# One sequence's first layer norm moved back in the order, and matrix products of constants added on TensorE

## The chip, the cores and the metric

The kernel runs on all 8 cores of one Trainium2 chip. Each core takes two of the 16 sequences and does the whole computation for them; the cores exchange nothing. The metric is the device time in microseconds of the slowest core.

## The reference

Four blocks run one after the other on x of shape (16, 256, 128), each behind a layer norm without weights:

```python
x = x + 0.5 * _L0_ffn_ref(_layernorm(x), ...)   # 16 experts of width 88, the two best of a softmax
x = x + _L0_attn_ref(_layernorm(x), ...)        # a state-space mixer with a convolution of 4 taps
x = x + 0.5 * _L0_ffn_ref(_layernorm(x), ...)   # the same experts again
x = x + 0.5 * _L1_ffn_ref(_layernorm(x), ...)   # 8 experts of width 256, two of them, and a shared one
x = x + _L1_attn_ref(_layernorm(x), ...)        # causal attention, 16 heads of 8
x = x + 0.5 * _L1_ffn_ref(_layernorm(x), ...)
```

An expert is `silu(x W1) * (x W3)` times W2, scaled by its gate.

## The kernel before, in words

A core holds its two sequences (q = 0 and 1) in SBUF as four tiles of 128 tokens by 128 features (`x`). Each layer works on one sequence and then on the other, so that one sequence's layer runs beside the next layer of the other. Matrix products are made from float16 parts: a weight or an activation is split into a high part (made on ScalarE) and a low part (VectorE or GpSimd), and three products high-high, high-low and low-high are summed in PSUM.

Every engine has its own queue of instructions, served in order. A queue is written by several generators ("tracks"): each yields a number from the table `AT` ahead of its instructions, and `interleave` merges the tracks by these numbers. The numbers are planned times of a schedule; at run time only their order matters, and engines wait for each other by semaphores. Numbers of the table lie below the trace's times, by about 13 us in the second half.

The norm of 256 rows (an entry of `BOUNDS`, index k; k = 0 is the first layer for q = 0, k = 1 for q = 1) takes these steps, each with its list in `AT`: `stats` (VectorE: mean and variance, lines 969 to 978, after `wait_x`, which for the first layer waits for the DMA of x), `rstd` (GpSimd: the power, line 628), `shift` (VectorE, line 992), `xn` (ScalarE, line 787), `T` (TensorE: transposes, line 1330), `xhi` (ScalarE, line 794) and `xlo` (VectorE, line 1002). `rows_shifted` waits for the power, `rows_normalised` for the shift, and so on.

In the first layer the order also holds the splitting of the first expert weights: `whi` (ScalarE, line 748, waits for a DMA) and `wlo` (VectorE, line 929), six chunks each; then for each step g of two expert tiles the gate product `A` and the up product `U` (TensorE, line 1370), the activation (ScalarE, line 810), the products of VectorE (lines 1090 and 1109), and `down` (TensorE, line 1423). Routing is on VectorE from line 1013 on; the gates are split on GpSimd (lines 650 to 653), transposed (TensorE, line 1360), copied (ScalarE, line 801) and spread over the experts' columns by a product (line 1405). The mixer's weights are prepared by `tap` products (line 1445). The weights of the other experts are loaded by SyncE once all six low parts are done.

In attention, `project` (line 1316), `spread` (lines 1552 and 1558), score products `first` and `second` (lines 1533 and 1537; the mask is a product of identity and mask, 512 columns), maxima (VectorE, line 1270), exponents (ScalarE, lines 898 and 900), their low part (GpSimd line 725 or VectorE line 1290) and products with the values (`pv`, line 1642) run for q = 0 and then for q = 1, beside the experts' steps of the other sequence.

`FILL_START` is 1: behind the first transposes one product of the identity with x is made into a bank (`idle_bank`) that nobody reads.

Of the kernel before, what the change touches and what calls it, by code (L numbers as in the profile page):

```python
# [24 lines left out]
NSEQ = BATCH // CORES  # L25
P = 128
SEQ = 256
TOK = NSEQ * SEQ
NT = TOK // P
ST = SEQ // P  # L30
# [9 lines left out]
EXPERT_TABLE = {kind: 3 * (k + 1) for kind, k in EXPERT_ROW.items()}  # L40


FILL_START = 1


HEADS, HD, STATE, TAPS = 4, 64, 64, 4
# [18 lines left out]
PER_STAGE = {"F0": (TILES["F0"] + 1) // 2, "F1": E1 + 1}  # L65
# [21 lines left out]
def interleave(*tracks):  # L87


    heads = [[at, k] for k, t in enumerate(tracks) if (at := next(t, None)) is not None]  # L90
    while heads:
        heads.sort()
        at, k = heads[0]
        later = next(tracks[k], None)
        if later is None:
            heads.pop(0)
        else:
            assert later >= at, (k, at, later)
            heads[0][0] = later


def build(nc, io):
    ctx = ExitStack()
    with ctx:
# [234 lines left out]
        def pair_wait(eng, q, name, done):  # L339
# [18 lines left out]
            "latelo": [39.62, 46.32, 48.01, 52.32, 54.01, 56.73, 60.74, 64.33, 66.61],  # L358
            "weights_hi": [32.0],
            "weights_lo": [33.1],  # L360
            "stats": [4.9, 6.51, 37.13, 61.76, 68.17, 88.62, 98.98, 114.15, 133.46, 161.63, 181.29, 211.41],
            "rstd": [6.51, 7.64, 38.27, 63.01, 69.3, 89.76, 100.12, 115.61, 134.68, 163.34, 182.42, 212.54],
            "shift": [7.51, 9.01, 39.48, 64.33, 70.39, 90.51, 100.87, 116.36, 135.43, 164.1, 184.57, 213.55],
            "xn": [7.78, 9.48, 39.96, 64.6, 70.66, 90.84, 101.14, 116.91, 136.22, 164.58, 184.83, 214.16],
            "T": [8.71, 11.13, 40.89, 65.53, 71.77, 91.77, 102.06, 120.51, 137.19, 165.51, 185.9, 215.09],
            "xhi": [9.21, 12.84, 41.76, 66.06, 73.26, 92.38, 103.96, 121.01, 138.02, 168.12, 186.52, 215.59],
            "xlo": [9.64, 17.92, 42.64, 66.49, 73.77, 92.81, 105.03, 121.52, 138.94, 168.55, 186.95, 216.02],
            "logits": [10.32, 18.7, 74.44, 93.28, 106.94, 124.72, 192.47, 218.23],
# [120 lines left out]
        DVE_PLO = [q * NU + n for q in range(NSEQ) for n in (2, 5)]  # L489
        DVE_PHI = []  # L490

        BY_TANH = [10, 11, 42, 43, 44, 45, 46]

        def f0_steps(g):
# [816 lines left out]
        def _(pe):  # L1311
# [5 lines left out]
                return ins  # L1317

            pe.wait_ge(zeroed, FILLS)
            pe.wait_ge(ident_loaded, 16)  # L1320

            def rows():
                for k, (kind, layer, q) in enumerate(BOUNDS):
                    yield AT["T"][k]
                    pe.wait_ge(S["r_xn_ready"], k + 1)
                    misc_wait(pe, ("rows", k), 0)
                    if k == A_ROWS[1]:
                        pe.wait_ge(S["e_h_ready"], 1 + max(g for g, st in enumerate(STEPS) if st.layer == 3))
                    for n, t in enumerate(seq_tiles(q)):
                        ins = nc.tensor.transpose(misc_of(("rows", k))[:, n * P:(n + 1) * P], xn[:, t, :], ident[:, :])  # L1330
                    ins.then_inc(S["r_xnT_ready"], 1)
                    if k == 0:
                        for _ in range(FILL_START):
                            nc.tensor.matmul(idle_bank[:, 0:SEQ], ident[:, :], x[:, 0:ST, :].rearrange("p t d -> p (t d)"), start=True, stop=True)

            def logits():
                for s, (kind, layer, q) in enumerate(STAGES):
                    yield AT["logits"][s]
                    e = {"F0": E0, "F1": E1}[kind]
                    if kind == "F0" or s == 2 * NSEQ:  # L1340
                        pe.wait_ge(router_lo, 1 if kind == "F0" else 2)
                    misc_wait(pe, ("rows", BOUNDS.index(STAGES[s])), 1)
                    misc_wait(pe, ("logits", s), 0)
                    for t in range(ST):
                        tok = slice(q * SEQ + t * P, q * SEQ + (t + 1) * P)
                        for n, (p, r) in enumerate(PASSES):
                            ins = nc.tensor.matmul(misc_of(("logits", s))[:, t * e:(t + 1) * e], xs[p][:, tok], wrs[kind][:, r, :],
                                                   start=t == 0 and n == 0, stop=n == 2, skip_group_check=True)
                    ins.then_inc(S["e_logits_ready"], 1)

            def gates_transposed():
                for s, (kind, layer, q) in enumerate(STAGES):
                    if kind == "F0":
                        yield AT["gatesT"][s]
                        if s == 0:
                            pe.wait_ge(router_loaded, ALL_ROUTER)
                        pe.wait_ge(S["e_parts"], s + 1)
                        misc_wait(pe, ("gatesT", s), 0)
                        for n, t in enumerate(seq_tiles(q)):
                            ins = nc.tensor.transpose(bTb[:, n * P:(n + 1) * P], gparts[:, t, :], identb[:, :])  # L1360
                        ins.then_inc(S["e_gatesT_ready"], 1)
# [265 lines left out]
            def weighted(q):  # L1627
# [24 lines left out]
                for t in range(ST):  # L1652
                    ins = nc.tensor.matmul(misc_bank[:, SEQ + t * P:SEQ + (t + 1) * P], oTa[:, t * P:(t + 1) * P], wo[:, :], start=True, stop=True)
                ins.then_inc(S["ya_ready"], 1)

            both = range(NSEQ)
            interleave(rows(), logits(), gates_transposed(), experts_gate(), experts_up(), gates_spread(), experts_down(), mixer(),
                       *(values(q) for q in both), *(attention(q) for q in both), *(weighted(q) for q in both))


# [92 lines left out]
```

## Time and profile before

| | us |
|---|---|
| three runs | 262.62, 261.6, 262.22 |
| their median | 262.22 |
| the profiled execution, its own time | 262.05 |
| its span, first to last instruction, slowest core (4) | 260.0 |
| spans of the eight cores | 257.5 to 260.0 |
| busy: PE, DVE, ACT, POOL | 217.4, 178.2, 150.9, 134.4 |

PE is TensorE, DVE VectorE, ACT ScalarE, POOL GpSimd, SP SyncE. Times in the profile are us from the span's start; in a timeline the first number is the start, the second the time (from the first start to the last end of a merged row), and brackets tell how long the engine stood idle before and what it waited for. PEclk is the clock that the chip granted to TensorE as a share of 2.4 GHz; 0.5 is 1.2 GHz.

### The profile page before, as it was taken

How to read it: one execution, taken by the hardware profiler on the slowest of the kernel's cores; microseconds unless marked ns; L12 is line 12 of the kernel's file. 1: busy time of each engine (PE TensorE's matmuls, PEld its weight loads, DVE VectorE, ACT ScalarE, POOL GpSimd, SP SyncE). 2: the span in 40 equal slices, each digit the busy share in tenths (PEclk: the TensorE clock that was granted, in tenths of full speed). 3: DMA queues.
4: the chain of work that ended last, by engine and by line, in shares of the span. 5: the costliest groups of instructions: out<-in, count | busy, mean ns of one | idle time of the engine just before them, and what ended most of it. 6: DMA issues, size and time to landing. Idle time of an engine off the chain costs nothing.

```text
span 260.0 us, 6356 instructions; the slowest of 8 cores (257.5 to 260.0 us)
## 1 busy us (share of the span) xinstructions
PE 217.4 (84%) x2398; PEld 170.9 (66%) x2398; DVE 178.2 (69%) x536; ACT 150.9 (58%) x258; POOL 134.4 (52%) x148
## 2 busy tenths in 40 slices
PE   0082999999769969979999999885976999999993
PEld 0061767797547748749898788553653477888892
DVE  2246795758648786887867867983167768877753
ACT  3164544899956735546575466258802399965460
POOL 3112534699896226537667463326601067975562
PEclk9998599999959999999999999999579599999999
DMA  5996549300000002200000000000000000000000
GB/s 134 292 349 149 160 146 275 127 0 4 1 0 3 0 0 73 92 3 0 4 4 0 3 3 0 3 0 4 0 3 0 3 0 4 3 4 3 20 3 20
DMA packets 7021, 12.27 MB, mean 47 GB/s; under 512 B 2256, under 2 KB 5072, under 8 KB 6480
## 3 DMA queue, kind: packets, MB, share of 16 engines
q1 hardware_dynamic: 6128, 10.48, 12.9%
q10 hardware_dynamic: 864, 1.40, 2.2%
q8 instruction: 19, 0.31, 0.5%
q14 instruction: 10, 0.08, 0.1%
HBM read 11.61 MB, written 0.26 MB: 46 GB/s over the span
## 4 chain that ended last, share of the span: by engine, by line
PE 48%; DVE 23%; ACT 10%; issue 9%; DMA 3%; DVEq 3%; POOL 2%; SPq 1%; ACTq 0%; POOLq 0%
PE set L1370 20%; PE bO L1423 10%; DVE stage_mem L1270 4%; DMA x<-x_dram 3%; DVE work_mem L1090 3%; PE set L1445 3%; DVEq L918 2%; PE set L1316 2%; DVE x L1138 2%; PE set L1558 2%; PE set L1533 2%; PE set L1405 1%; PE set L1537 1%; ACT work_mem L810 1%; DVE work_mem L1109 1%
## 5 line engine op out<-in xcount | busy, mean ns | idle before, releaser
L660 POOL TENSOR_TENSOR work_mem<-work_mem 128x512 f16<-128x512 f32 (+1 forms) x60 | 68.0, 1137 | 51.0 <-ACT work_mem L819 50.5
L819 ACT ACTIVATE work_mem<-work_mem 128x512 f16<-128x512 f32 (+1 forms) x60 | 36.7, 616 | 31.8 <-DVE work_mem L1090 24.5
L810 ACT ACTIVATE work_mem<-set 128x512 f32<-128x512 f32 (+1 forms) x60 | 34.6, 576 | 23.1 <-PE set L1370 17.6
L1090 DVE TENSOR_TENSOR work_mem<-work_mem,set 128x512 f32<-128x512 f32 (+1 forms) x53 | 35.6, 671 | 15.0 <-PE set L1370 7.5
L1423 PE MATMUL bO<-w2F1hi,work_mem 128*128 128x128 f16 x288 | 27.9, 219 | 1.5 <-DVE x L1138 1.4
L725 POOL TENSOR_TENSOR seq_mem<-work_mem,seq_mem 128x1024 f16<-128x1024 f32 x8 | 17.0, 2130 | 19.6 <-ACT seq_mem L900 19.6
L628 POOL TENSOR_TENSOR rstd<-vpe,neghalf 128x2 f32<-128x2 f32 x12 | 8.8, 732 | 27.2 <-DVE vpe L978 27.2
L1423 PEld LDWEIGHTS bO<-w2F1hi,work_mem 128*128 128x128 f16 x288 | 19.9, 98 | 3.2 <-DVE x L1138 2.1
L1138 DVE SCALAR_TENSOR_TENSOR x<-bO,rgate,x 128x128 f32<-128x128 f32 x64 | 19.3, 344 | 2.5 <-PE bO L1423 2.2
L1109 DVE TENSOR_TENSOR work_mem<-work_mem,set 128x512 f32<-128x512 f32 (+1 forms) x24 | 15.3, 639 | 4.1 <-PE set L1405 3.2
L787 ACT ACTIVATE xn<-x,shift,rstd 128x128 f32<-128x128 f32 x24 | 10.5, 484 | 12.6 <-DVE shift L992 12.6
L1330 PE MATMUL bT<-ident,xn 128*128 128x128 f32 x20 | 4.9, 334 | 14.4 <-ACT xn L787 14.3
L1423 PE MATMUL bO<-w2F0hi,work_mem 128*128 128x128 f16 x176 | 16.4, 219 | 0.7 <-POOL work_mem L660 0.6
L1370 PE MATMUL set<-xhi,w1uF1hi 128*128 128x256 f16 x72 | 14.1, 277 | 1.4 <-DVE work_mem L1090 1.1
L1270 DVE TENSOR_REDUCE stage_mem<-set 128x8 f32<-128x1024 f32 x12 | 14.4, 1218 | 0.7 <-PE set L1537 0.5
L898 ACT ACTIVATE work_mem<-set 128x1024 f32<-128x1024 f32 x12 | 12.4, 1030 | 3.9 <-PE set L1537 3.9
L1370 PE MATMUL set<-xhi,w1gF1hi 128*128 128x256 f16 x72 | 14.0, 277 | 0.1
L1370 PE MATMUL set<-xlo,w1gF1hi 128*128 128x256 f16 x72 | 14.0, 277 | 0.0
L1370 PE MATMUL set<-xhi,w1gF1lo 128*128 128x256 f16 x72 | 14.0, 277 | 0.0
L1423 PE MATMUL bO<-w2F1lo,work_mem 128*128 128x128 f16 x144 | 13.9, 219 | 0.0
L1370 PE MATMUL set<-xhi,w1uF1lo 128*128 128x256 f16 x72 | 13.8, 274 | 0.0
L1370 PE MATMUL set<-xlo,w1uF1hi 128*128 128x256 f16 x72 | 13.7, 273 | 0.0
(259 smaller groups left out, 572.2 us busy)
## 6 DMA issues: line engine op xcount, KB each, us to landing
conv_mem<-convw_dram SPq DMA_DIRECT2D x1, 2304.0 KB, 16.0
stage_mem<-w1g_dram SPq DMA_DIRECT2D x1, 1152.0 KB, 7.5
stage_mem<-w1u_dram SPq DMA_DIRECT2D x1, 1152.0 KB, 11.8
stage_mem<-w_dram SPq DMA_DIRECT2D x1, 1152.0 KB, 14.1
conv_mem<-spreadm_dram SPq DMA_DIRECT2D x1, 512.0 KB, 4.2
stage_mem<-w1g_dram SPq DMA_DIRECT2D x1, 448.0 KB, 11.6
stage_mem<-w_dram ACTq DMA_DIRECT2D x1, 448.0 KB, 12.4
stage_mem<-w1u_dram SPq DMA_DIRECT2D x1, 448.0 KB, 12.5
```

What stands on the lines that cost most here:

```text
L660: pool.tensor_tensor(ehh[1][:, g % HHDEEP, 0:w], eh[:, g % HDEEP, 0:w], ehh[0][:, g % HHDEEP, 0:w], ALU.subtract)\
L725: pool.tensor_tensor(plo[:, n % PRING, :], pt[:, n % PTRING, :], phi[:, n % PRING, :], ALU.subtract).then_inc(S["plo_pool"], 1)
L787: ins = act.activation(xn[:, t, :], x[:, t, :], ACT.Identity, scale=rstd[:, t:t + 1], bias=shift[:, t:t + 1])
L810: act.activation(eact[:, g % 2, 0:st.width], gate_bank[:, 0:st.width], func, scale=scale).then_inc(S["e_act_ready"], 1)
L819: act.activation(ehh[0][:, g % HHDEEP, 0:w], eh[:, g % HDEEP, 0:w], ACT.Copy).then_inc(S["e_hhi_ready"], 1)
L898: act.activation(pt[:, n % PTRING, :], src, ACT.Exp, scale=AD ** -0.5)
L1090: return dve.tensor_tensor(dst, act_of(g), up, ALU.mult)
L1109: dve.tensor_tensor(dst, act_of(g), spread_gates[:, 0:st.width], ALU.mult).then_inc(S["e_h_ready"], 1)
L1138: ins = dve.scalar_tensor_tensor(row, down_half[:, t * P:(t + 1) * P], rgate[:, st.stage, t, e:e + 1], row, ALU.mult, ALU.add)
L1270: dve.tensor_reduce(dst, pair_of(q, name)[:, :].rearrange("p (h k) -> p h k", k=P), AX, ALU.max, negate=True)\
L1370: ins = nc.tensor.matmul(dst[:, half * SEQ:(half + 1) * SEQ], W[name, st.kind][p][:, t * P:(t + 1) * P], xs[r][:, tok], start=n == 0 and h ...
L1423: ins = nc.tensor.matmul(down_half[:, t * P:(t + 1) * P], ehh[p][:, g % HHDEEP, half * SEQ + t * P:half * SEQ + (t + 1) * P], W["w2", st.k ...
```

## The change

On the second sequence's first norm (k = 1) five numbers of the order grow: statistics 6.51 to 9.9, power 7.64 to 10.9, shift 9.01 to 11.3, norm 9.48 to 11.9, transposes 11.13 to 12.6. They now stand behind the first sequence's low part (9.64).

On TensorE the one product behind the first transposes goes. In its place come 16 products of 512 columns of zeros (`gT`, set to zero at the start) ahead of the wait for the identity matrix, 24 more at four places of the start (`IDLE_EARLY`), and 41 products of identity and mask, 512 columns each, at eleven places between the numbers 151.9 and 185.9 (`IDLE_LATE`), into the gate bank, which no step uses there. Nobody reads any of these results.

```diff
-FILL_START = 1
+FILL_START = 16
...
-            "stats": [4.9, 6.51, 37.13, ...
-            "rstd": [6.51, 7.64, 38.27, ...
-            "shift": [7.51, 9.01, 39.48, ...
-            "xn": [7.78, 9.48, 39.96, ...
-            "T": [8.71, 11.13, 40.89, ...
+            "stats": [4.9, 9.9, 37.13, ...
+            "rstd": [6.51, 10.9, 38.27, ...
+            "shift": [7.51, 11.3, 39.48, ...
+            "xn": [7.78, 11.9, 39.96, ...
+            "T": [8.71, 12.6, 40.89, ...
...
+        IDLE_EARLY = [(8.708, 2), (11.383, 6), (12.603, 4), (14.198, 12)]
+        IDLE_LATE = [(151.948, 2), (153.348, 3), (158.883, 7), (163.443, 2), (165.518, 2), (169.563, 3), (173.723, 9), (179.463, 4),
+                     (181.808, 3), (183.558, 4), (185.908, 2)]
...
             pe.wait_ge(zeroed, FILLS)
+
+            def zero_products(n):
+
+                for _ in range(n):
+                    nc.tensor.matmul(idle_bank[:, :], gT[:, 0:P], gT[:, :], start=True, stop=True)
+
+            zero_products(FILL_START)
             pe.wait_ge(ident_loaded, 16)
+
+            def idle_early():
+                for at, n in IDLE_EARLY:
+                    yield at
+                    zero_products(n)
+
+            def idle_late():
+
+                for at, n in IDLE_LATE:
+                    yield at
+                    wait_gate_bank(pe, NSEQ * (PER_STAGE["F0"] * 2 + PER_STAGE["F1"]))
+                    for _ in range(n):
+                        nc.tensor.matmul(gate_bank, identb[:, :], maskq[:, :], start=True, stop=True)
...
-                    if k == 0:
-                        for _ in range(FILL_START):
-                            nc.tensor.matmul(idle_bank[:, 0:SEQ], ident[:, :], x[:, 0:ST, :].rearrange("p t d -> p (t d)"), start=True, stop=True)
...
-            interleave(rows(), logits(), gates_transposed(), ...
+            interleave(idle_early(), idle_late(), rows(), logits(), gates_transposed(), ...
```

## Rows read from the trace of the kernel before

**Rows 1.** The page: busy tenths of PE and granted clock, 40 slices.
```profile
PE   0082999999769969979999999885976999999993
...
PEclk9998599999959999999999999999579599999999
```

**Rows 2.** Timeline of DVE, 8 to 42 and 162 to 222 us.
```profile
11.32 0.49 DVE L969 BATCH_NORM_STATS2 stats<-x 128x6 f32<-128x128 f32 x2 [4.71 <-DMA x<-x_dram]
...
16.67 0.19 DVE L1013 TENSOR_SCALAR rlg<-bT 128x32 f32<-128x32 f32 x1 [1.44 <-PE bT L1347]
...
19.25 1.09 DVE L929 SCALAR_TENSOR_TENSOR w1gF0lo<-stage_mem,w1gF0hi 128x896 f16<-128x896 f32 x1
...
32.39 1.29 DVE L929 SCALAR_TENSOR_TENSOR w2F0lo<-stage_mem,w2F0hi 128x896 f16<-128x896 f32 x1
...
209.34 0.69 DVE L1089 SCALAR_TENSOR_TENSOR work_mem<-work_mem,set 128x512 f32<-128x512 f32 x1 [1.22 <-PE set L1370]
```

**Rows 3.** Timeline of POOL, 0 to 42 us.
```profile
6.16 1.01 POOL L628 TENSOR_TENSOR rstd<-vpe,neghalf 128x2 f32<-128x2 f32 x1 [3.97 <-DVE vpe L978]
```

**Rows 4.** Timeline of ACT, 8 to 42 and 162 to 222 us.
```profile
12.67 0.88 ACT L787 ACTIVATE xn<-x,shift,rstd 128x128 f32<-128x128 f32 x2 [4.72 <-DVE shift L992]
...
17.02 0.94 ACT L748 ACTIVATE w1gF0hi<-stage_mem 128x896 f16<-128x896 f32 x1
...
178.44 0.88 ACT L787 ACTIVATE xn<-x,shift,rstd 128x128 f32<-128x128 f32 x2 [0.83 <-DVE shift L992]
```

**Rows 5.** Timeline of PE, 0 to 36 us.
```profile
13.69 0.66 PE L1330 MATMUL bT<-ident,xn 128*128 128x128 f32 x2 [13.69 <-ACT xn L787]
...
24.59 0.37 PE L1360 MATMUL bT<-identb,gparts 128*128 128x128 bf16 x2 [3.36 <-issue]
25.52 0.59 PE L1405 MATMUL set<-gT,sel 128*128 128x256 bf16 x2 [0.56 <-ACT gT L801]
...
34.18 2.10 PE L1445 MATMUL set<-conv_mem,win 128*128 128x384 f32 x6
```

**Rows 6.** Stretches: busy us (instructions) of PE, PEld, DVE, ACT, POOL, then clock, DMA.
```profile
174.50:181.30 6.80, 4.13 (x93) 3.04 (x92) 2.39 (x14) 5.29 (x8) 5.34 (x4) 1.00 0.02 4
181.40:188.20 6.80, 6.80 (x74) 4.24 (x73) 1.49 (x3) 5.88 (x8) 4.21 (x2) 0.50 0.00 0
...
191.60:195.00 3.40, 3.35 (x37) 2.70 (x38) 1.29 (x3) 0.00 (x0) 0.00 (x0) 0.51 0.00 0
...
201.90:208.70 6.80, 6.66 (x46) 3.27 (x44) 4.78 (x6) 2.37 (x6) 0.00 (x0) 0.50 0.01 2
...
24.40:31.20 6.80, 6.06 (x35) 4.09 (x36) 4.00 (x11) 2.94 (x6) 2.93 (x4) 0.50 0.59 165
```

**Rows 7.** Timeline of SP's queue: DMA issues, 0 to 40 us.
```profile
1.75 0.42 SPq L562 DMA_DIRECT2D ident<-ident_dram  x1
...
2.70 0.47 SPq L566 DMA_DIRECT2D stage_mem<-w1g_dram  x1
```

**Rows 8.** DMA issues: KB each, us from issue to landing.
```profile
stage_mem<-w1g_dram SPq DMA_DIRECT2D x1, 448.0 KB, 11.6
...
ident<-ident_dram SPq DMA_DIRECT2D x1, 64.0 KB, 7.2
```

**Rows 9.** Timeline of PE, 160 to 212 us.
```profile
174.21 0.61 PE L1533 MATMUL set<-maskk,identb 128*128 128x512 bf16 x2 [0.27 <-ACT seq_mem L900]
...
179.37 0.44 PE L1330 MATMUL set<-ident,xn 128*128 128x128 f32 x2 [1.28 <-ACT xn L787]
...
191.65 0.79 PE L1642 MATMUL bT<-va,seq_mem 128*128 128x9 f16 x24 [1.95 <-DVE seq_mem L1290]
```

**Rows 10.** The chain that ended last, 160 to 222 us: start, us, what.
```profile
185.38 2.69 PE set L1316 x12
...
193.30 1.71 PE set L1558 x8
...
203.27 0.60 PE set L1537 x6
```

More of the change, by code:

```diff
@@ L360, in build @@
             "weights_lo": [33.1],
[L361 to L365, printed above, removed]
+            "stats": [4.9, 9.9, 37.13, 61.76, 68.17, 88.62, 98.98, 114.15, 133.46, 161.63, 181.29, 211.41],
+            "rstd": [6.51, 10.9, 38.27, 63.01, 69.3, 89.76, 100.12, 115.61, 134.68, 163.34, 182.42, 212.54],
+            "shift": [7.51, 11.3, 39.48, 64.33, 70.39, 90.51, 100.87, 116.36, 135.43, 164.1, 184.57, 213.55],
+            "xn": [7.78, 11.9, 39.96, 64.6, 70.66, 90.84, 101.14, 116.91, 136.22, 164.58, 184.83, 214.16],
+            "T": [8.71, 12.6, 40.89, 65.53, 71.77, 91.77, 102.06, 120.51, 137.19, 165.51, 185.9, 215.09],
             "xhi": [9.21, 12.84, 41.76, 66.06, 73.26, 92.38, 103.96, 121.01, 138.02, 168.12, 186.52, 215.59],
@@ L1656, in _ @@
             both = range(NSEQ)
-            interleave(rows(), logits(), gates_transposed(), experts_gate(), experts_up(), gates_spread(), experts_down(), mixer(),
+            interleave(idle_early(), idle_late(), rows(), logits(), gates_transposed(), experts_gate(), experts_up(), gates_spread(), experts_down(), mixer(),
                        *(values(q) for q in both), *(attention(q) for q in both), *(weighted(q) for q in both))
```

## Prediction, made before the changed kernel had run

> **What bounds the kernel now.** I read the 40 slices first: TensorE (PE) is busy at 9 tenths or more in most of the span, idle for two slices at the start, and its granted clock falls below 9 tenths in four places, from about 20 to 33 us, at 72, from 182 to 195 and at 201 us [rows 1]. So PE is the bound in most stages, and two kinds of time are open to the change: the start, where PE has no work, and the stretches in which PE works at 1.2 instead of 2.4 GHz. The timelines of the single engines say what the start waits for. VectorE (DVE) stands still for 4.71 us until 11.32, for the rows of the second sequence [rows 2]. Behind that wait in its queue stands the shift of the first sequence's norm, although GpSimd's power for it was done at 6.16 + 1.01 = 7.17 [rows 3]. ScalarE (ACT) then takes the norm at 12.67 [rows 4] and PE starts at 13.69 [rows 5]. This is an order problem, not a landing problem: only the second sequence's rows are late. The stretches show the clock: full from 174.5 to 181.3, where PE was busy only 4.13 of 6.80 us, and half right after it, and half again from 201.9 to 208.7; at the start half from 24.4 to 31.2, after a gap of 3.36 us [rows 5, 6].
>
> **Part 1, the statistics and norm of the second sequence moved back.** Nothing is added or removed; five entries of the order change, on DVE (statistics, shift), GpSimd (power), ACT (norm) and PE (transposes). I follow the first sequence. Shift at 7.2 (after 7.17), norm of two tiles 0.88 from about 7.9 on, so done near 8.8 [rows 3, 4]. PE's identity matrix was issued at 1.75 and takes 7.2, so lands at 8.95 [rows 7, 8]; this is the next bound, and it covers the 16 products now put ahead of it. With two more products (0.44) the transposes come at about 9.4, 4.3 earlier than 13.69 [rows 5]. The first step's products follow, and its logits are there at about 11.3. DVE has the moved statistics ahead of the routing: it waits there for the landing at 11.3, works about 1.1 us, and begins routing near 12.4, where it was 16.67 [rows 2]: this new wait costs 1 us and still leaves 4.3.
>
> The gain is then cut by a landing. The high part of the second chunk of gate weights needs a transfer issued at 2.70 that takes 11.6: 14.3 [rows 7, 8]. ACT has it ahead of the moved norm, of the second step's activation and of the rest, so these queue until 14.3; the copy takes 0.94, to 15.25 [rows 4]. DVE's low part waits for that, 1.09 us, to 16.35 [rows 2]; DVE's own work (2.58 us from routing to that place, plus the moved shift) would bring it there at about the same 15.2. In the profile this low part ended at 20.34 and the transposes of the gates came 4.25 later, at 24.59, through the rest of routing and GpSimd's split [rows 2, 5]. So they can come at 20.6: 4.0 earlier. PE has 4 + 12 products on its way there: after the second sequence's transposes (norm 15.2 to 16.1, transposes to 16.6) they take 16 x 0.22 = 3.5 (the price is derived under part 2), to 20.1, then the third step's gate product 0.65. So 20.75, a loss of 0.15: they fit, but without slack. The gates' spread then starts near 21.7 instead of 25.52, 3.85 earlier [rows 5].
>
> From there to the first tap product the profile has 34.18 - 25.52 = 8.66 us, of which 5.7 at half clock [rows 5, 6]. With products in every longer gap I expect the clock to stay full. PE's share would shrink by 2.85, but DVE's gated products, low parts and second routing then come last (its last low part of these weights ends at 33.68 now [rows 2]); adding its instructions in their order gives 7.0 us for the stretch. Gain 1.65, so the tap products start at 28.7, 5.5 earlier. From there PE runs without a gap to the end of the first stage, so 5.5 arrives there. Later loads don't undo it: the late expert weights are issued when that last low part is done, which itself moves by 5. Bounds of this part: 3.85 if only the order pays, 6.7 if PE's whole half-rate saving does (3.85 + 2.85). I take 5.5.
>
> **Part 2, 41 products of constants in the first attention stages.** Price of one: at half clock a product of 256 columns costs 2.69 / 12 = 0.22 [rows 10]; these have 512 columns, so they cost as much at full clock and 0.44 at half. Where they stand, by the order numbers:
> - Seven ahead of the second score product of the transposed kind, which waited only 0.27 at 174.21 [rows 9]. They take 1.5, so it comes 1.2 later, and its exponent on ACT too. ACT had 0.83 idle ahead of the second sequence's norm at 178.44 [rows 4], so 0.4 goes on.
> - Two and two around 177 and 180, in gaps (1.28 at 179.37 [rows 9]): nothing. Two and three at 167 and 168.5: PE waits for DVE's maxima there, nothing.
> - Three ahead of the second projection: this waits for ACT to free its bank until 185.3 anyway, and the work before it gets shorter by more than 0.65 at full clock: hidden.
> - Nine ahead of the last probability product, 2.0 in a gap of 1.95 [rows 9]: 0.1.
> - Four, three and four between 196.6 and 201, each in a gap about as long; two ahead of the scores at 203: 0.2 together.
>
> What they buy is the clock. Projection: 12 products, 2.69 now, 1.3 at full clock, gain 1.35 [rows 10]. From 191.65 on the spread of the projection (1.71 for 8 products now, 0.87 then [rows 10]) and its neighbours gain 1.4. From 203.27 to the first hidden product at 209.34 [rows 2, 10] PE holds the chain with 5.9 us of work at half clock; at full clock 2.95 less, of which DVE's maxima give back about 0.2. Sum 1.35 + 1.4 + 2.75 - 0.4 - 0.1 - 0.2 = 4.8. After that DVE and ACT, all moved alike, carry it to the end. Bounds: above, half of the busy time in the three stretches at half clock, (6.8 + 3.35 + 6.66) / 2 = 8.4 if all of it were on the path [rows 6]; below, a loss (third rival).
>
> Beside this a page of the Trainium skill speaks against part 2: TensorE: Matmul & The Clock Gate, section Why this matters for your kernels, ties drops in mid-kernel to long idle gaps between bursts. By that rule the late drops, which have no gap longer than 1.28 or 1.95 us ahead of them [rows 9], would not come from idleness. The trace disagrees as far as it goes: the clock fell after a stretch with many short gaps.
>
> **Sum.** Against the profiled execution's own 262.05 (span 260.0 and 2.05 around it; the median of the runs shown is 262.22): 262.05 - 5.5 - 4.8 = 251.75, so 251.8.
>
> **The rivals.**
> 1. *The first late drop stays.* The stretch up to 181.3 gets few products (four of them, 0.85 us). If the clock is half until the projection, the three products ahead of it cost 3 x 0.44 = 1.3 on the path and the projection gains nothing: part 2 gives 4.8 - 1.35 - 1.3 = 2.15 or some more, so 254. For it: PE is busy 4.13 of 6.80 there, too little now [rows 6]. Against: the moved score product and the seven fall into it too.
> 2. *Part 1 gives only the order's 3.85, or part 2 only breaks even.* The first: 262.05 - 3.85 - 4.8 = 253.4. For it: landings of the start set the pace. The second: 262.05 - 5.5 = 256.5.
> 3. *Slower: products of constants do not hold the clock.* Then each of the 41 costs 0.44 in a queue that is served in order. At the seven: 3.1 less 0.27 and 0.83, 2.0; three ahead of the projection 1.3; nine 4.0 in 1.95, 2.0; the 11 after them 4.8, about half of it in gaps, 2.4; two 0.9. Sum 8.6. With part 1 that is 262.05 - 5.5 + 8.6 = 265.2; if the zero products at the start don't count either, the 16 ahead of the gates' transposes take 7.0 instead of 3.5, part 1 is all but gone, and it is 270. The point from which it decides: the granted clock from 177 to 209 again at half as in rows 6. Against: in the profile mask and identity products, constants too, stand in stretches that go back to full clock. By the rule of the Trainium skill's page named above (TensorE: Matmul & The Clock Gate, Why this matters for your kernels) the late half of this rival would follow too, as there is no long gap to fill.
> 4. *The move does not do what it says*: something else late in the queues (the landing at 14.3 and what is queued behind it on ACT) takes the place of the old wait, and part 1 gives nothing: 262.05 - 4.8 = 257.3. Against: that landing is 2.7 ahead of the copy that uses it now, at 17.02 [rows 4, 7, 8].
>
> **How the numbers follow.** Forecast 0.60 (250 to 253); first late drop stays 0.15 (254); second rival 0.13 (253.4 to 256.5); fourth 0.02 (257.3); slower 0.08 (265.2 to 270); part 1 eaten and part 2 even, within half a per cent, 0.02. Half a per cent, 1.3 us, is about what a measurement of this kernel can tell from no change. Low end 250.0: part 1 at its upper bound, 6.7, with 5.4 of part 2. High end 257.5: between part 2 at nothing (256.5) and both at their low side (258.2). So faster 0.90, same 0.02, slower 0.08.
>
> **What would show it.** Part 1: DVE's idle time of 4.71 gone or cut to the wait ahead of routing, transposes near 9.4, gates' transposes near 20.7, first tap product near 28.7. Part 2: granted clock 1.00 from 21 to 31 and from 177 to 209; second score product 1.2 later against its predecessor; projection of 12 products 1.3 long; 203 to 209 shrunk to 3.4. Wrong, if ACT does not take the second weights chunk near 14.3, if gates' transposes wait for PE's constants, or if the drop near 72 grows.

## Result and profile after

| kernel | us, median (lowest to highest) | kernel before beside it | ratio, 95% interval |
|---|---|---|---|
| changed | 253.9 (253.1 to 254.1) | 262.1 | 0.968 (0.965 to 0.971) |
| changed, on another chip | 255.9 (255.3 to 256.5) | 264.1 | 0.970 (0.967 to 0.972) |

The change makes the kernel 8.2 us faster; the forecast was 10.3, from the profiled execution's 262.05 to 251.8. (Some executions of a program on eight cores run slower as a whole, whatever the kernel; they are left out here and below.) The profiled execution took 254.1, its slowest core 252.1, where it had been 260.0. The experiments ran on several chips, so each ratio is taken against the kernel before on the same chip.

The code's lines move by 3 down to TensorE's part and by 20 to 23 from there on (the transposes are L1353, the gates' transposes L1380, tap products L1465, zero products L1327, late products of constants L1343).

The page's rows of PE and granted clock, which answer to [rows 1]:

```profile
PE   6797999998398879989999999998999999999993
...
PEclk9999999999859999999999999999599999999999
```

Of the four falls two have left the page, at 20 to 33 us and at 201. One near 70 is left, and one late, at about 177 to 183. The page shows the slowest core, which is now core 6 (before it was core 4), and a page of another core would look different. In the trace all cores fall near 65 to 74 us, but only cores 1, 5 and 6 fall near 176 to 183. By the spans of the cores these three are the slowest:

```profile
core 0: 249.6 us, clock 0.979
core 1: 252.0 us, clock 0.973
core 2: 250.2 us, clock 0.978
core 3: 250.1 us, clock 0.978
core 4: 248.7 us, clock 0.983
core 5: 251.5 us, clock 0.971
core 6: 252.1 us, clock 0.972
core 7: 249.6 us, clock 0.978
```

**The start.** Timeline of PE, core 6, against [rows 5] (the rows of before are of core 4; core 6's own transposes came at 13.17 before):

```profile
2.25 5.53 PE L1327 MATMUL set<-gT 128*128 128x512 bf16 x16 [2.25 <-POOL va L612]
...
9.31 0.38 PE L1353 MATMUL bT<-ident,xn 128*128 128x128 f32 x2
...
14.71 3.62 PE L1327 MATMUL set<-gT 128*128 128x512 bf16 x16
...
19.29 0.27 PE L1380 MATMUL bT<-identb,gparts 128*128 128x128 bf16 x2 [0.31 <-issue]
20.12 0.38 PE L1425 MATMUL set<-gT,sel 128*128 128x256 bf16 x2 [0.56 <-ACT gT L804]
...
27.14 2.10 PE L1465 MATMUL set<-conv_mem,win 128*128 128x384 f32 x6
```

Timeline of DVE, against [rows 2]:

```profile
10.49 0.48 DVE L972 BATCH_NORM_STATS2 stats<-x 128x6 f32<-128x128 f32 x2
...
11.47 0.18 DVE L1016 TENSOR_SCALAR rlg<-bT 128x32 f32<-128x32 f32 x1
...
13.94 1.09 DVE L932 SCALAR_TENSOR_TENSOR w1gF0lo<-stage_mem,w1gF0hi 128x896 f16<-128x896 f32 x1
```

Timelines of POOL and of ACT, against [rows 3, 4]:

```profile
18.94 0.24 POOL L656 TENSOR_TENSOR gparts<-gres,gparts 128x32 bf16<-128x32 f32 x1 [0.16 <-issue]
```

```profile
12.66 0.95 ACT L751 ACTIVATE w1gF0hi<-stage_mem 128x896 f16<-128x896 f32 x1 [1.00 <-DMA stage_mem<-w1g_dram]
```

The 4.71 us of DVE are gone, and on core 6 no wait took their place: the second sequence's rows had landed when DVE came to them at 10.49 (on four of the eight cores DVE still waits 0.3 to 0.6 us there). ACT does wait for the second weights chunk, but only until 12.66. The sixteen zero products ahead of the gates' transposes end at 18.33 (14.71 + 3.62), before POOL has the gates split (18.94 + 0.24), so they are hidden; PE stands idle for 0.31 us behind the gate products that follow them.

**The late part.** The stretches (columns as in [rows 6]) of core 6, and the fourth of them on core 4, which does not fall:

```profile
24.40:31.20 6.80, 6.80 (x52) 4.83 (x50) 6.24 (x20) 2.91 (x7) 3.87 (x7) 1.00 0.73 160
...
67.60:74.40 6.80, 6.04 (x34) 4.59 (x33) 2.07 (x11) 2.21 (x6) 5.79 (x5) 0.50 0.01 2
170.00:176.80 6.80, 5.56 (x105) 3.48 (x104) 2.73 (x11) 6.22 (x10) 4.21 (x4) 1.00 0.01 1
176.80:183.60 6.80, 6.61 (x56) 4.03 (x57) 0.44 (x2) 4.94 (x6) 4.21 (x2) 0.50 0.01 2
...
197.00:201.00 4.00, 3.96 (x44) 2.04 (x42) 3.70 (x5) 1.90 (x4) 0.00 (x0) 1.00 0.00 0
```

```profile
176.80:183.60 6.80, 6.62 (x95) 4.38 (x95) 3.22 (x6) 4.63 (x7) 4.22 (x2) 1.00 0.01 2
```

At half clock PE does 56 instructions from 176.8 to 183.6, core 4 does 95. The chain that ended last shows what core 6 does there, and core 4's chain the same place (start, us, what; answers to [rows 10]):

```profile
168.27 1.51 PE set L1343 x7
...
179.83 1.39 PE set L1343 x3
181.22 2.55 PE set L1319 x12
...
185.41 1.96 PE set L1343 x9
```

```profile
178.06 0.75 PE set L1343 x3
178.81 0.05 issue
178.87 1.47 PE set L1319 x12
```

On core 6 the three products of constants ahead of the projection take 1.39 on the path, and the projection's 12 products 2.55, about as long as before (2.69). DVE then waits for them, on core 6 and on core 4:

```profile
183.81 0.69 DVE L1256 SCALAR_TENSOR_TENSOR stage_mem<-set,ropes 128x512 f32<-128x512 f32 x1 [6.57 <-PE set L1319]
```

```profile
180.38 0.69 DVE L1256 SCALAR_TENSOR_TENSOR stage_mem<-set,ropes 128x512 f32<-128x512 f32 x1 [3.94 <-PE set L1319]
```

**Where the time went.** Starts of the same instruction, median of the eight cores, after less before (us; one profiled execution of each kernel; the last three columns are for the kernels of the first four experiments, told below):

| | before | changed | early parts | move | zeros |
|---|---|---|---|---|---|
| first transposes | 12.7 | -3.9 | -3.8 | -4.2 | -0.7 |
| first gates' spread | 24.5 | -4.5 | -4.7 | -4.0 | +0.2 |
| first tap product | 32.8 | -5.8 | -5.8 | -4.5 | -1.1 |
| sums of the first stage (DVE L1120) | 44.7 | -5.6 | -5.5 | -4.6 | -0.9 |
| second sequence's mixer sum (DVE L1225) | 99.1 | -4.5 | -4.8 | -3.7 | +0.2 |
| fifth exponential of scores (ACT L901) | 179.9 | -4.4 | -4.8 | -3.7 | +0.2 |
| second sequence's projection read (DVE L1256) | 186.9 | -5.2 | -4.8 | -3.9 | -0.1 |
| second sequence's attention added (DVE L1304) | 228.2 | -8.9 | -5.0 | -4.5 | -0.6 |
| end | 259.0 | -8.8 | -5.0 | -4.6 | -0.7 |

Three stretches of it, as durations over all cores of each kernel, so that a shift from further ahead drops out:

| | first to second mixer sum | fifth exponential to projection | projection to attention added |
|---|---|---|---|
| before | 22.2 to 23.8 | 6.4 to 7.2 | 40.0 to 41.8 |
| changed | 22.6 to 23.8 | 5.7 on five cores; 7.9, 8.4, 8.4 | 37.6 |
| late part alone | 22.3 to 23.9 | 5.7 on four; 7.0, three 7.9 | 37.6 |
| more late products | 22.4 to 23.7 | 5.7 | 37.6 |
| late, second group alone | 22.3 to 23.9 | 6.3 to 7.2 | 37.6 to 37.8 |
| second layer filled | 21.9 to 22.1; two 23.5 | 5.7 on three; 7.1, 7.1, 7.1, 8.4, 8.4 | 37.6 |
| both additions | 21.9 to 22.1 | 5.7 | 37.6 |
| both, without first late group | 21.9 to 22.1 | 6.3 to 7.2 | 37.6 to 37.9 |

### The profile page after: what moved, and what is told of

It reads as the page before. It is cut to its first block, busy times and chain, and to the rows that moved or that the text cites. A ratio compares the mean times of both kernels' runs of the same rounds, so it can differ in the third digit from the quotient of the medians.

```text
span 252.1 us, 6513 instructions; the slowest of 8 cores (248.7 to 252.1 us)
## 1 busy us (share of the span) xinstructions
PE 229.0 (91%) x2477; PEld 173.9 (69%) x2477; DVE 178.6 (71%) x536; ACT 150.5 (60%) x258; POOL 134.1 (53%) x148
## 4 chain that ended last, share of the span: by engine, by line
PE 49%; DVE 22%; ACT 10%; issue 7%; DVEq 5%; POOL 3%; DMA 3%; SPq 0%; ACTq 0%; POOLq 0%
PE set L1390 18%; PE bO L1443 10%; DVE work_mem L1093 3%; DVEq L921 3%; DVE stage_mem L1273 3%; DMA ident<-ident_dram 3%; PE set L1327 2%; PE set L1343 2%; PE set L1319 2%; DVE work_mem L1112 2%; DVE x L1141 2%; PE bT L1662 2%; PE set L1465 2%; PE set L1578 1%; DVE req L1068 1%
## 5 line engine op out<-in xcount | busy, mean ns | idle before, releaser
L822 ACT ACTIVATE work_mem<-work_mem 128x512 f16<-128x512 f32 (+1 forms) x60 | 36.7, 616 | 32.1 <-DVE work_mem L1093 24.5
L631 POOL TENSOR_TENSOR rstd<-vpe,neghalf 128x2 f32<-128x2 f32 x12 | 8.5, 708 | 26.6 <-DVE vpe L981 26.6
L901 ACT ACTIVATE work_mem<-set 128x1024 f32<-128x1024 f32 x12 | 12.4, 1037 | 4.4 <-PE set L1557 4.3
L1273 DVE TENSOR_REDUCE stage_mem<-set 128x8 f32<-128x1024 f32 x12 | 14.3, 1218 | 0.5 <-PE set L1557 0.5
L1327 PE MATMUL set<-gT 128*128 128x512 bf16 x40 | 11.2, 437 | 3.3 <-POOL va L612 2.2
```

What stands on the lines that cost most here:

```text
L822: act.activation(ehh[0][:, g % HHDEEP, 0:w], eh[:, g % HDEEP, 0:w], ACT.Copy).then_inc(S["e_hhi_ready"], 1)
L901: act.activation(pt[:, n % PTRING, :], src, ACT.Exp, scale=AD ** -0.5)
L1273: dve.tensor_reduce(dst, pair_of(q, name)[:, :].rearrange("p (h k) -> p h k", k=P), AX, ALU.max, negate=True)\
L1327: nc.tensor.matmul(idle_bank[:, :], gT[:, 0:P], gT[:, :], start=True, stop=True)
```

## Experiments

The theory: the change works by order (the move) and by clock (the products); what it misses is clock again, at 176 to 183 us on some cores and near 70 us on all. The rivals: products that only stand in the way, a landing, or an order of waits.

**1. The early parts alone.** `IDLE_LATE` is empty; the move and all zeros stay.

```diff
-        IDLE_LATE = [(151.948, 2), (153.348, 3), ... (185.908, 2)]
+        IDLE_LATE = []
```

> The change without its 41 late products (the list of late places is empty). Theory (the parts add, and what the forecast missed is a late clock drop that stays on three cores): 257.5, in 256.5 to 258.5: part 1 gives 5.4 on a core by the end of the first stage and about 1 is given back by 112 us; the late drops are all there, as before. Rival (the late products cost as much as they give, and part 1 is the whole gain): 254 to 255.

Measured: 256.9, 257.1 and 259.6 us, two of them in the theory's 256.5 to 258.5, ratio 0.984 (0.976 to 0.991); in the table 5.5 us are gained by the first sums, 4.8 left at the second mixer sum, 5.0 at the end. Late, the clock falls as before. The early parts keep 5 us, and 0.6 us of what they had gained goes again between the first stage's sums and the second mixer sum, before any late product.

**2. The late part alone.** The five numbers, the order of the start and its one product are as in the kernel before.

```diff
# against the kernel before; idle_late is the change's
+        IDLE_EARLY = []
+        IDLE_LATE = [(151.948, 2), (153.348, 3), ... (185.908, 2)]
```

> The kernel before with the 41 late products alone; order of the start and its one product are the old ones. Theory: the drops near 190 and 200 us go on all cores, the first one, near 180, stays on some; a core without it gains 5, one with it 2.3, so the slowest core comes at 258 to 260. Rival (late products give nothing by themselves): 262 or more.

Measured: two times, 258.6 and 260.7, where 258 to 260 were expected; the median core gains 3.3 at the end. The fall at 180 to 187 us stays on cores 0, 3 and 6, and core 2 falls at 185; the other late falls are gone on all. The parts add up: 5.0 + 3.3 = 8.3 of the 8.8 of the whole.

**3. The move alone,** and **4. the zeros alone.**

```diff
 # 3: the five numbers of the change; no zeros, no late products
-        IDLE_EARLY = [(8.708, 2), (11.383, 6), (12.603, 4), (14.198, 12)]
+        IDLE_EARLY = []
-            zero_products(FILL_START)
+   # the one product of the kernel before, behind the first transposes
 # 4: zeros at the start; the five numbers of the kernel before
-            "stats": [4.9, 9.9, 37.13, ...
+            "stats": [4.9, 6.51, 37.13, ...
 # 3 and 4
-        IDLE_LATE = [(151.948, 2), (153.348, 3), ... (185.908, 2)]
+        IDLE_LATE = []
```

> The move of the second sequence's norm alone; no product of constants at all, the one old product behind the first transposes kept. Theory (two effects, order and clock): the first transposes come at 9 to 9.5, but at 1.2 GHz, the clock falls again in the gap ahead of the gates' transposes, and the first tap product comes 3.5 to 4.5 earlier than before instead of 5.8: 258 to 259.5. Rival (the order is all of part 1): as with the zero products, 257.5.

> The 40 zero products at the start alone; the order of the norms is the old one, no late products. Theory: VectorE waits for the second rows as before, first transposes at 12 to 13.7; the clock is full from the first products on and in the stretch after the gates' transposes, so the first tap product comes 1.5 to 2.5 earlier: 260 to 261. Rival (zeros don't count for the clock, or the queue time eats it): 262 or more.

Measured for the move: 257.9 to 259.0, ratio 0.985 (0.981 to 0.989); 4.5 us at the first tap product, as expected. So the zeros add 1.3 there (5.8 less 4.5). Little of that is left at the end, where the early parts have gained 5.0 and the move alone 4.6, and the two ratios, 0.984 and 0.985, can't be told apart. Measured for the zeros alone: 261.3 and 262.8, no difference from the kernel before that can be told; expected were 260 to 261. The stretches of core 7 of that kernel say why:

```profile
8.00:11.30 3.30, 0.09 (x1) 0.00 (x0) 0.23 (x2) 0.00 (x0) 0.00 (x0) 1.00 0.96 266
11.30:18.10 6.80, 4.27 (x25) 2.98 (x26) 3.61 (x18) 3.47 (x7) 1.40 (x2) 0.54 1.03 343
21.00:31.00 10.00, 8.97 (x74) 5.95 (x73) 7.52 (x23) 4.46 (x9) 4.43 (x7) 1.00 0.62 160
```

The zeros run out, PE then stands idle for 5.26 us until the first transposes at 13.36, and the clock falls at 11.8, over the first steps; in exchange it stays full from 21 to 31, where it was half. The fall was shifted, not avoided: without the move the zeros have nothing to bridge to.

**5. More late products,** in the gaps that were left ahead of the fall.

```diff
-  ... (163.443, 2), (165.518, 2), (169.563, 3), ...
+  ... (163.443, 4), (165.3, 1), (165.518, 2), (168.3, 2), (169.563, 3), ...
```

(These are five; the sixth, behind the second norm's transposes, which the expectation names, was not put in.)

> The changed kernel with six more products of constants among the late ones, in the gaps of TensorE that are left ahead of the attention of the second sequence's scores: four for two ahead of the third score pair, one more ahead of the transposes of the second norm, one more behind them, two ahead of the third product of probabilities and values (1.3 us in all, into gaps that sum to 1.4 us on core 6). Theory: the changed kernel misses its forecast because the clock still falls at 176 to 183 us on cores 1, 5 and 6; these products keep it up there, the three cores come to the 248.7 to 250.2 us of the others, and the time is 251.5 to 252.5 us. Rival: what is left is not the clock, the products only stand in the way, and the time stays or grows by their 1.3 us: 253.7 to 255.3 us.

Measured: 253.3 against 264.4, ratio 0.960 (0.957 to 0.963), which on the first chip's 262.1 would be 251.5, the lower end of the theory's range. No core falls late any more, and all eight take 5.7 us to the projection. Stretches of core 6:

```profile
170.00:176.80 6.80, 6.53 (x111) 3.88 (x109) 2.73 (x11) 6.17 (x10) 4.25 (x4) 1.00 0.00 1
176.80:183.60 6.80, 6.75 (x113) 4.62 (x112) 2.86 (x8) 4.92 (x8) 4.21 (x2) 1.00 0.01 2
```

PE is busy 6.53 us instead of 5.56 in the stretch ahead, and the clock holds in the next. The gaps had been short; the longest ones in PE's timeline of the change, core 6 (as [rows 9], where gaps of 1.28 and 1.95 us stood):

```profile
173.06 0.43 PE L1557 MATMUL set<-qka 32*128 32x128 f16 x16 [0.49 <-ACT qka L882]
173.82 0.44 PE L1353 MATMUL set<-ident,xn 128*128 128x128 f32 x2 [0.33 <-ACT xn L790]
...
177.00 0.78 PE L1662 MATMUL bT<-va,seq_mem 128*128 128x9 f16 x24 [0.41 <-DVE seq_mem L1293]
```

**6. The second layer filled.** PE waits 3.0 us for the mixer's norm from 64.1 on, and then 0.8; twelve and three products of the transposed gates (`gT`) with themselves go in. The two waits in the change, core 6:

```profile
67.12 0.66 PE L1535 MATMUL set<-ident,seq_mem 128*128 128x128 f32 x4 [3.01 <-DVE seq_mem L1216]
...
68.54 0.69 PE L1353 MATMUL bT<-ident,xn 128*128 128x128 f32 x2 [0.76 <-ACT xn L790]
```

```diff
+        IDLE_MIDDLE = [(60.9, 12), (65.0, 3)]
+                for at, n in IDLE_MIDDLE:
+                    yield at
+                    wait_gate_bank(pe, NSEQ * PER_STAGE["F0"])
+                    for _ in range(n):
+                        nc.tensor.matmul(gate_bank, gT[:, 0:P], gT[:, :], start=True, stop=True)
```

> The changed kernel with fifteen products more in the second layer: twelve in the 3.0 us in which TensorE waits ahead of the transposes of the mixer's norm (64.1 to 67.1 us on core 6) and three in the 0.8 us behind these. Theory: the microsecond that is given back between 71 and 95 us is the fall of the clock at 65 to 74 us (and, on four cores, at 78 to 82 us), which now lies over later work than before; with the products the clock stays up there, the second mixer sum (94.6 us in the median) comes 1 to 2.5 us earlier and the time is 251.5 to 253 us, with the late fall as it is. Rival: the microsecond is lost to an order of waits on the other engines; the clock stays up but the second mixer sum and the time stay within 0.3 us (253.5 to 254.3 us). Second rival: the twelve products run at half rate, stand in front of the transposes for 2 us and the time is 255 to 256 us.

Measured: 254.4 against 264.4, ratio 0.962 (0.957 to 0.966), or 252.0 on the first chip's 262.1, in the theory's range. The fall at 65 to 74 is gone on all cores, the one at 77 to 82 left on two. Core 6:

```profile
67.60:74.40 6.80, 6.52 (x58) 5.13 (x56) 3.89 (x17) 3.74 (x8) 5.93 (x5) 1.00 0.01 2
```

In 6.8 us PE does 58 instructions where it did 34. The stretch between the mixer sums takes 21.9 to 22.1 us on the six cores that don't fall, 23.6 in the median of the change: 1.7 us less. The lost microsecond was clock. The late fall, still there on five cores, hides part of it in the time.

**7. The late part without its first group** (no product ahead of the group of nine).

```diff
-        IDLE_LATE = [(151.948, 2), (153.348, 3), (158.883, 7), (163.443, 2), (165.518, 2), (169.563, 3), (173.723, 9), ...
+        IDLE_LATE = [(173.723, 9), (179.463, 4), (181.808, 3), (183.558, 4), (185.908, 2)]
```

(22 late products stay, not the 21 of the expectation.)

> The changed kernel without the first nineteen of its late products; the 21 from the first sequence's probabilities on (the group of nine, four, three, four and two less the one group before, behind the projection) stay. Theory of the prediction's sum: the first late fall (178 to 188 us before) comes back on every core, the ones behind it stay away, and of the late gain of 4.8 us only the 2.75 of the last stretch less small prices remains: 258.3 (the early parts alone) less 2.3 to 2.9, so 255.3 to 256.2 us. Rival: the falls hang together, and with the first one back the later ones come back at least in part: 257 to 258.3 us. Other rival: the first fall costs nothing that lasts, and the time is the 253.9 us of the changed kernel.

Measured: 255.7 against 264.4, ratio 0.967 (0.965 to 0.969), no slower than the whole change (0.968 and 0.970). The first late fall is back on every core, the later ones are not (37.6 to 37.8 us in the last column of the stretches, against 40.0 to 41.8). The theory, taken as a ratio to 262.1, would have been 0.974 to 0.978; it missed, and the other rival, the time of the whole change, holds: the first group's 19 products bring nothing to the time. Where the clock holds they save 1.3 to 1.5 us up to the projection on four cores and 0.7 on one; where it does not they cost 0.7 to 1.3 (7.9 and 8.4 us, where the same cores took 7.1 to 7.2 before), and the slowest of eight cores sets the time.

**8. The change again, and 9. both additions,** the second layer's products with two more at number 73.5 and the five late ones, on one chip.

```diff
+        IDLE_MIDDLE = [(60.9, 12), (65.0, 3), (73.5, 2)]
+  ... (163.443, 4), (165.3, 1), (165.518, 2), (168.3, 2), (169.563, 3), ...
```

> The changed kernel as it is, once more, beside the next one. The chip of the last three kernels ran the kernel before in 264.4 us rather than 262.1, so times of different chips do not compare; ratios do only if the change gains the same share on both. Expected: 0.968 of the kernel before on the same chip (0.965 to 0.971). If the last three ratios (0.960, 0.962, 0.967) owe something to their chip and not to their products, this one comes out under 0.965 there.

> The changed kernel with both additions: the fifteen products in the second layer and two more ahead of the segment sums behind them (TensorE waits 0.65 us there, and two cores still fell at 77 to 79 us), and the six more late ones. Theory: what the change left on the table is two falls of the clock, one in each place; on every core the granted clock stays full from 55 us to the end of the program, the gains add (1.6 us in the second layer by the medians of the last runs, 1.5 to 2 us late on the cores that fell there), and the time is 3 to 4 us under that of the changed kernel on the same chip, ratio to the kernel before 0.953 to 0.958. Rival: one hides the other, or the products themselves cost what they bring, and the time is within 1.5 us of the better of the two alone, ratio 0.959 to 0.962.

Measured: the change 255.9, both additions 251.2, beside 264.1: ratios 0.970 (0.967 to 0.972) and 0.952 (0.949 to 0.954). 4.7 us more than the change alone, more than the theory's 3 to 4. No core falls between 55 and 245 us; the page's clock row of the slowest core (the two 8 in it are the third value of the clock, told of in the last section):

```profile
PEclk9999998899999999999999999999999999999999
```

This is the fastest kernel of the study.

**10. Both additions without the first late group.** `IDLE_LATE` as in 7, `IDLE_MIDDLE` as in 9.

> The best kernel so far (both additions) without the late products ahead of the group of nine: the 19 of the change and the six added to them are left out, 21 late ones and the seventeen of the second layer stay. The scores and the projection of the second sequence (from the first sequence's last exponential to the end of the projection) took 5.7 us on a core where the clock held there, 6.3 to 7.2 us where no product was laid, and 7.9 to 8.4 us where the products were laid and the clock fell all the same. Theory: the first group is worth 1.3 to 1.6 us only where it holds on all eight cores, and less than nothing where it does not; the fall at 172 to 182 us is back on every core, the later ones stay away, and the ratio to the kernel before is 0.956 to 0.959 (1.2 to 1.9 us behind the best). Rival: the fall comes back later and longer and takes the softmax of the second sequence with it: 0.960 to 0.966.

Measured: 0.958 (0.955 to 0.960), as expected (it leaves 22 late products, not 21, and leaves out five added ones, not six). All eight cores fall at 170 to 182 us, for 6.8 or 10.2 us. Complete, the first group is worth 0.6% or 1.6 us (0.958 less 0.952, on two chips); in the change, where it held on five cores of eight, nothing.

**11. and 12. Both additions without the zeros at the start,** first with the one product of the kernel before ahead of the first transposes, then behind them, where it had been.

```diff
# IDLE_MIDDLE and IDLE_LATE as in 9
-        IDLE_EARLY = [(8.708, 2), (11.383, 6), (12.603, 4), (14.198, 12)]
+        IDLE_EARLY = []
...
-            zero_products(FILL_START)
...
+                    if k == 0:   # 11: ahead of the transposes, 12: behind them
+                        nc.tensor.matmul(idle_bank[:, 0:SEQ], ident[:, :], x[:, 0:ST, :].rearrange("p t d -> p (t d)"), start=True, stop=True)
```

> The best kernel so far (both additions) with the start's zero products taken out (sixteen and the four later groups, 24), and the kernel before's one product ahead of the first transposes put back. Here no fall of the clock follows in the middle that could give the early gain back. Theory: the zeros are worth what they were by the first tap, 1.0 to 1.4 us, and the clock falls once for 3.4 or 6.8 us between 18 and 25 us; ratio to the kernel before 0.9555 to 0.957. The prediction's own figure would be 1.65 us: 0.958. Rival: the products further on hold the clock only from the state that the zeros leave behind, so the falls near 65 and 175 us come back too, and the ratio is over 0.963.

> As the last kernel (no zeros at the start, both additions behind), but with the one product of the input behind the first transposes, where the kernel before had it; in the last kernel it stood ahead of them, and they came 0.99 us behind its start. Theory: of the 1.85 us by which the last kernel reached the first sums later than the same kernel with zeros (41.0 against 39.15 us in the medians), 0.85 to 1.0 was that place and the rest, 0.85 to 1.2, is what the zeros are worth; the first sums come at 40.0 to 40.3 us and the ratio to the kernel before is 0.9555 to 0.9575. Rival: the place costs nothing, as the transposes' successors wait for ScalarE, and the zeros are worth the whole 1.85 us: first sums at 40.8 to 41.2, ratio 0.9585 to 0.962.

Measured: 0.962 (0.959 to 0.965) and 0.9585 (0.956 to 0.961) against 0.952 with the zeros. For 11 that is outside the theory's range (0.9555 to 0.957). The place of the one product makes no difference outside the intervals: the first tap product comes at 29.2 and 29.1 us in the medians. (The first stage's sums, by which the two were to be told apart, came at 41.8 in the second, since the clock of that chip went to the third value that the last section tells of.) With the zeros the tap product came at 26.6 in experiment 9 and 27.0 in 10, so here they are worth 2.1 to 2.6 us by then, and 1.8 to 2.7 by the ratios times 262, against 1.3 in experiment 3. The clock falls once or twice between 15 and 27 us, for 3.4, 6.8 or 10.2 us in all depending on the core; what decides the length stays open. What the zeros are worth goes with this length: up to the tap products experiment 12 has the order of experiment 3, and yet they came 0.7 us later, with 6.8 us at half clock on seven cores and 3.4 on one, where 3 had 3.4 on six and 6.8 on two. With the zeros a fall is rarer, not impossible: in the profiled executions of 1, 7 and 10 one core of eight still fell for 3.4 us near 22. The falls to half at 65 and 175 us do not come back: the products further on hold the clock by themselves.

## Why the prediction was right, and where it missed

The time was in the range (250.0 to 257.5) and faster was right, but the likeliest case (250 to 253) did not happen: rival 1 did, on three of the eight cores. Its price was 254.

**Part 1** was forecast as 5.5, in 3.85 of order and 1.65 of clock. At the first expert sums 5.6 had arrived. The split was another: at the gates' spread the move alone had brought 4.0, by the first tap product 4.5, with a fall of 3.4 us on six cores where it had been 6.8 on six; the zeros add 1.3 there (experiments 1, 3). The steps of it: transposes at 9.4 forecast, 9.31 on core 6; the stretch from the gates' spread to the tap product 7.0 forecast, 27.14 - 20.12 = 7.02. Two waits ended earlier than forecast: routing began at 11.47 (12.4 forecast), and the weights chunk was there at 12.66 instead of 14.3. The forecast had read both landings from core 4, where they were the latest of the eight: before, DVE came to the second rows at 9.59 to 10.80 on the other seven cores and at 11.32 on core 4, and the chunk's transfer took 8.8 to 11.0 there and 11.6 on core 4 (9.9 on core 6 of the change). The sixteen zeros and the gate product behind them were to end 0.15 too late, "without slack"; 0.31 was left.

**"5.5 arrives there"** held for the first stage, and the sum then carried it unchanged to the end. That is the step that failed in part 1: 1.0 us goes again between the two mixer sums (from the median start of the first to that of the second 22.5 before and 23.5 after). In the profiled executions of experiments 1, 5, 7 and 8, with the same start, it was 0.4 to 0.8, so 1.0 is the upper end. The fall near 72 was left out of the sum; its only trace in the forecast is the last sign of being wrong, "if the drop near 72 grows". Its length stayed 6.8 us, but on core 6 it came only 3.0 us earlier (67.6 instead of 70.6) while the work came 5.4 earlier, so it ends 3.1 us behind the first mixer sum instead of 0.8, over the work that follows; and on four cores instead of one a second fall of 3.4 us comes near 80. Experiment 6 shows that it was the clock.

**Part 2** was forecast as 4.8. From the projection on it was right: 1.4 + 2.75 - 0.1 - 0.2 = 3.85 forecast, 41.24 - 37.58 = 3.66 measured in the median. The projection's own 1.35 is right on four cores (7.1 to 5.7), 0.7 on core 3, and wrong in sign on three, where the clock is half and the three products of constants lie on the path with 1.39 (rival 1 had priced them at 1.3). The seven products cost 0.1, not 0.4: from the first read of scores to the fifth exponential 16.48 us before and 16.58 after. The step that failed is "what they buy is the clock" for the stretch up to 181.3. The forecast had weighed the four short products there as rival 1 with a chance of 0.15, but as one outcome for the kernel, where it is one for each of eight cores: three missed here, two when the change ran again, five in experiment 6. One is enough, as the slowest core sets the time.

**Sum.** Core 6, the slowest after, gained 6.5 against its own 258.6 before, where 10.3 were forecast. Of the 3.8 that miss, 0.1 are in the first stage (5.4 for 5.5), 1.1 between the mixer sums, and 2.9 behind the fifth exponential (2.3 for 5.2, with the projection on the wrong side); the seven products give 0.3 back. Slowest to slowest it was 7.9, as the base of the forecast was another core: core 4 with 260.0. Its first transposes at 13.69 were the latest (the others from 11.96 on), and it gained 11.3, more than forecast, and is the fastest core after. So that rival 1's 254 was met this closely is in part luck: it left out the 1.1 between the mixer sums and stood on core 4's 260.0, 1.4 above core 6's 258.6, and the two nearly cancel.

**The other rivals.** Order alone (253.4) or a part 2 that breaks even (256.5): neither; the zeros add 1.3 to the move's 4.5 by the first tap product, and the late part brings 3.3 alone. Slower (constants do not hold the clock): fell, the clock rises under the zeros at the start (last section) and is full under products late. The landing in place of the wait (257.3): fell, as above.

**The rule cited in the prediction,** the Trainium skill, TensorE: Matmul & The Clock Gate, section Why this matters for your kernels, ties falls in mid-kernel to long idle gaps between bursts. Near 65 us the trace agrees: the fall came with a wait of 3.0 us, and products in it took it away. At 176 us it does not: the longest gap between 170.0 and 176.8 was 0.49, and with five products in such gaps the clock held (experiment 5).

## What to carry to other kernels

Filling short gaps to hold the clock pays only when it succeeds on every core: done on five of eight cores it gave nothing here, and where it failed the fillers themselves lay on the path at half rate. A saving early in a kernel moves the work and the later falls of the clock by different amounts (5.4 and 3.0 us here); look at the next fall before carrying the saving to the end. Work from all cores, not from the slowest one's profile alone: here another core was slowest after the change, and landings read from the slowest one were the latest of all.

## What was not expected of the hardware

On three of the chips the granted clock was at a third value, 0.81, from about 36 us on, for 15 us on some cores, for 3.5 to 8 on others and on a few not at all; on one of these chips again for 6.5 us near 129 us. Stretches of the change on such a chip (experiment 8), core 2 and core 7:

```profile
40.00:52.00 12.00, 12.00 (x102) 9.41 (x100) 7.67 (x21) 10.40 (x18) 9.10 (x8) 0.81 0.02 8
```

```profile
40.00:52.00 12.00, 11.78 (x114) 9.65 (x113) 8.27 (x23) 11.21 (x20) 9.72 (x9) 0.98 0.23 86
```

From the first to the second expert sums core 2 took 26.9 us and core 7 25.7. On these chips the kernel before took 264.1 to 264.4 instead of 262.1 to 263.0; that the clock is the reason was not tested.

At the start the row of the granted clock reads 1.00 also where TensorE runs at the lower level. The first sixteen zeros took 5.53 us, the later sixteen 3.62. On core 6 the first ten of the first sixteen start 0.40 to 0.43 us apart, near the 0.44 that the prediction worked out for half clock, and the last six 0.22 apart. The trace's first record of the clock is at 6.14 us, where this changes, and the row shows 1.00 ahead of it. In the kernel before, core 4's first record is at 17.57 us, and the products of its first steps start half as far apart from there on:

```profile
15.42 0.63 PE L1370 MATMUL set<-xhi,w1gF0lo 128*128 128x256 f16 x2
...
18.09 0.38 PE L1370 MATMUL set<-xhi,w1gF0lo 128*128 128x256 f16 x2
```

(Each row lasts from the start of its first product to the end of its second; single products of 256 columns start 0.21 us apart in the first row and 0.11 in the second.) So beside the four falls of the page the kernel before had a stretch at 1.2 GHz under its first products, which the prediction did not count. In the change the zeros have it instead: its first step's products, from 10.17 on, start 0.11 apart.
